# First loop of a fused graph network: from a pair of batches per step to one frame per batch

### What does this kernel compute?

```python
x = x + gnn0(layernorm(x), adj)      # masked attention of 8 heads of 32, relu, then @ Wo
x = x + ffn0(layernorm(x))           # gates = z @ gate_w, sinkhorn over all tokens, top tokens routed to experts
x = x + gnn1(adj, layernorm(x))      # two graph-attention layers, 4 heads of 128, then 1 head of 256
x = x + ffn1(layernorm(x))           # 8 experts mixed by a softmax

def gnn0(z, adj):                    # per batch
    q, k, v = heads(z @ Wq), heads(z @ Wk), heads(z @ Wv)
    s = where(adj, q @ k.T / sqrt(32), -inf)
    return relu(softmax(s) @ v) @ Wo
```

### Which lines change?

A *frame* belongs to one batch. Frame f runs the four score units of batch f, and in fixed slots between them: the normalisation, query/key and value products of batch f+1; the last two transposes and last three value products of batch f-1 and its `o_sb` and `oT`; and of batch f-2 the product with Wo, `x1`, moments, second normalisation and gate products. `near(i, g, d)` names batch f+d, and `has(d)` is true where it exists. There are 36 frames (four of them at the edges, without a batch of their own). The first unit's scores, the transposed z, the query/key and the value products use `big[0]`; the other three units' scores use `big[1]`. `masked`, `probs` and `probsT_*` are indexed by the unit instead of by the batch. The copy of x on GpSimd is gone in both loops; the residual input is loaded straight into `x_keep` by a DMA of its own (in the first loop a second load of x, in the second loop in place of the load to `x_in`). The weights are split after the first z. The number of products, exponentials and row maxima is the same.

```diff
+        def frames(frame, eng):
+            for f in range(-2, 2):
+                frame(f // 2, f % 2, lambda d, f=f: 0 <= f + d < B)
+            with eng.Fori(0, STEPS - 3) as r:
+                for g in range(2):
+                    frame(r + 1, g, lambda d: True)
+            for f in range(B - 4, B + 2):
+                frame(f // 2, f % 2, lambda d, f=f: 0 <= f + d < B)
...
         def _(sp):
+            def frame(i, g, has):
+                if has(1) and has(3):
+                    j, h = near(i, g, 1)
+                    sp.wait_ge(z_ready.sem, z_ready.now(j, h + 1))
+                    sp.wait_ge(mask_ready.sem, mask_ready.now(j, h + 1))
                     apart(sp)
+                    load(*near(i, g, 3))
+                if has(-2):
+                    rows = bass.ds((i - 1) * (2 * N) + g * N, N)
+                    sp.wait_ge(x1_ready.sem, x1_ready.now(i - 1, g + 1))
+                    sp.dma_start(tiles(x1_dram[rows, :]), x1[g][:, :, :]).then_inc(x1_stored[g].sem, 16)
+                if has(0):
+                    sp.dma_start(x_keep[g][:, :, :], tiles(x[i * 2 + g])).then_inc(xk_loaded[g].sem, 16)
...
         def _(pool):
-            def keep_x(i):
-                for g in range(2):
-                    pool.wait_ge(x_loaded[g].sem, x_loaded[g].now(i))
-                    pool.wait_ge(x1_ready[g].sem, x1_ready[g].before(i))
-                    apart(pool)
-                    nc.gpsimd.tensor_copy(x_keep[g][:, :, :], x_in[g][:, :, :]).then_inc(x_kept[g].sem, 1)
...
-                    if k == 0:
-                        keep_x2(s)
...
         def _(act):
+            def frame(i, g, has):
...
+                if has(0):
+                    unit_exps(0)
+                if has(1):
+                    act.wait_ge(z_turned.sem, z_turned.now(j, h + 1))
+                    nc.scalar.activation(zT_hi[h][:, :, :], z_turn(0), ACT.Copy, scale=SPLIT).then_inc(zT_ready.sem, 1)
+                if has(-1):
+                    keep_probs(p, q, 3)
+                if has(0):
+                    unit_exps(1)
+                if has(1):
+                    act.wait_ge(qk_made.sem, qk_made.now(j, h + 1))
+                    nc.scalar.activation(qT[h][:, :, :], big4(0)[:, 0:KD, :], ACT.Copy, scale=QSCALE / SPLIT ** 4)
+                    nc.scalar.copy(kT[h][:, :, :], big4(0)[:, KD:2 * KD, :]).then_inc(q_kept.sem, 1)
+                if has(0):
+                    keep_probs(i, g, 0)
+                    unit_exps(2)
+                if has(-2):
+                    act.wait_ge(z2_turned.sem, z2_turned.now(i - 1, g + 1))
+                    nc.scalar.activation(z2T_hi[g][:, :, :], work2(g), ACT.Copy, scale=SPLIT).then_inc(z2T_ready.sem, 1)
+                if has(1):
+                    act.wait_ge(v_made.sem, v_made.now(j, h + 1))
...
+                if has(0):
+                    keep_probs(i, g, 1)
+                    unit_exps(3)
+                if has(-1):
+                    act.wait_ge(o_turned.sem, o_turned.now(p, q + 1))
+                    nc.scalar.copy(oT[q][:, :, :], work2(q)).then_inc(oT_ready.sem, 1)
+                if has(0):
+                    keep_probs(i, g, 2)
...
         def _(pe):
+            def frame(i, g, has):
...
+                if has(0):
+                    scores(0)
+                if has(-1):
+                    turn_probs(p, q, 2)
+                if has(-2):
+                    pe.wait_ge(oT_ready.sem, oT_ready.now(i - 1, g + 1))
...
+                if has(-1):
+                    values(p, q, 1)
+
+                if has(0):
+                    scores(1)
+                if has(1):
...
+                    transposes(z_turn(0), z[h]).then_inc(z_turned.sem, 1)
+                if has(-1):
+                    turn_probs(p, q, 3)
+                    values(p, q, 2)
+                if has(1):
...
+                    pe.wait_ge(zT_lo_ready.sem, zT_lo_ready.now(j, h + 1))
...
+
+                if has(0):
+                    scores(2)
+                    turn_probs(i, g, 0, first=not has(-1))
+                if has(-2):
+                    pe.wait_ge(z2_ready.sem, z2_ready.now(i - 1, g + 1))
+                    transposes(work2(g), z[g]).then_inc(z2_turned.sem, 1)
+                if has(-1):
+                    values(p, q, 3)
+
+                if has(0):
+                    scores(3)
+                if has(1):
+                    pe.wait_ge(q_kept.sem, q_kept.now(j, h + 1))
...
+                if has(0):
+                    turn_probs(i, g, 1)
+                if has(-1):
+                    pe.wait_ge(o_ready.sem, o_ready.now(p, q + 1))
+                    transposes(work2(q), o_sb[q]).then_inc(o_turned.sem, 1)
+                if has(-2):
+                    pe.wait_ge(z2T_lo_ready.sem, z2T_lo_ready.now(i - 1, g + 1))
...
+                if has(0):
+                    if has(-2):
+                        pe.wait_ge(gates_kept.sem, gates_kept.now(i - 1, g + 1))
+                    values(i, g, 0)
...
         def _(v):
+            def frame(i, g, has):
...
+                if has(0):
+                    row_max1(0)
+                if has(-1):
+                    probs_low(p, q, 2)
+                if has(1):
...
+                    normalise(h, z[h], x_in[h], z_ready.sem)
+
+                if has(0):
+                    row_max1(1)
+                if has(-2):
...
+                if has(1):
+                    v.wait_ge(zT_ready.sem, zT_ready.now(j, h + 1))
+                    low_part(zT_lo[h][:, :, :], z_turn(0), zT_hi[h][:, :, :], SPLIT).then_inc(zT_lo_ready.sem, 1)
...
+                if has(-1):
+                    probs_low(p, q, 3)
+                if has(-2):
+                    v.wait_ge(x1_ready.sem, x1_ready.now(i - 1, g + 1))
+                    moments(link, g, x1[g], var2_ready.sem)
+
+                if has(0):
+                    row_max1(2)
+                if has(-2):
+                    v.wait_ge(rstd2_ready.sem, rstd2_ready.now(i - 1, g + 1))
...
+                    normalise(g, z[g], x1[g], z2_ready.sem)
+                if has(0):
+                    probs_low(i, g, 0)
+
+                if has(-1):
...
+                if has(0):
+                    row_max1(3)
+                if has(-2):
...
+                    low_part(z2T_lo[g][:, :, :], work2(g), z2T_hi[g][:, :, :], SPLIT).then_inc(z2T_lo_ready.sem, 1)
+                if has(1):
+                    v.wait_ge(v_hi_kept.sem, v_hi_kept.now(j, h + 1))
+                    low_part(v_lo[h][:, :, :], z_turn(0), v_hi[h][:, :, :], 1 / SPLIT).then_inc(v_lo_kept.sem, 1)
+                if has(0):
+                    probs_low(i, g, 1)
+                if has(-2):
+                    v.wait_ge(gates_made.sem, gates_made.now(i - 1, g + 1))
...
+                if has(2):
+                    v.wait_ge(x_loaded[g].sem, x_loaded[g].now(i + 1))
+                    moments(link, g, x_in[g], var_ready.sem)
```

More of the change, by code:

```diff
@@ L377, in store_x1, with load @@
[L377 to L387, removed]
+            def load(i, g):
+                sp.dma_start(x_in[g][:, :, :], tiles(x[i * 2 + g])).then_inc(x_loaded[g].sem, 16)
+                sp.dma_start(adj_in[g][:, :, :], tiles(adj[i * 2 + g])).then_inc(adj_loaded[g].sem, 16)
@@ L393, in _ @@
             sp.dma_start(gw_sb[:, :, :], gate_w[0].rearrange("(c p) n -> p c n", p=P)).then_inc(weights_in, 16)
[L394 to L404, removed]
+            frames(frame, sp)
             for g in range(2):
                 sp.wait_ge(x1_stored[g].sem, x1_stored[g].after_all(STEPS))
-                sp.wait_ge(gates_kept[g].sem, gates_kept[g].after_all(STEPS))
+            sp.wait_ge(gates_kept.sem, gates_kept.after_all(STEPS))
             sp.dma_start(ew_sb[:, :, :], expert_w.rearrange("(c p) k n -> p c (k n)", p=P)).then_inc(ew_loaded, 16)
@@ L521, in _, with inverse_root1 @@
[L521 to L533, removed]
+            def inverse_root1(i, g, ready, done):
+                pool.wait_ge(ready.sem, ready.now(i, g + 1))
+                nc.gpsimd.tensor_tensor(rstd[g][:, :], var[g][:, :], minus_half[:, :], ALU.pow).then_inc(done.sem, 1)
@@ L536, in _ @@
+            frames(frame, pool)
             pool.wait_ge(s_step, BM_COLMAX)
@@ L688, in _, with keep_probs @@
-            for g in range(2):
-                turned_z_hi(g, z_turned, zT_ready, 0, 1)
-            for g in range(2):
-                keep_qk(0, g)
-                keep_v_hi(0, g)
-            first_exps(0, 0)
-            first(0, False, 1)
-            with act.Fori(0, STEPS - 2) as i:
-                first(i + 1, True, i + 2)
-            first(STEPS - 1, True, None)
-            for g in range(2):
-                turned_z(g, z_turned, zT_ready, STEPS - 1, 2)
+            def keep_probs(i, g, u):
+                for h in range(2):
+                    n = 8 * g + 2 * u + h + 1
+                    act.wait_ge(turn_made.sem, turn_made.now(i, n))
```

(193 more changed lines are left out.)

372 lines of the change are left out of this document (79 added, 293 removed).

### What did one profiled run look like?

One profiled execution on the slowest core, in us unless ns is written; L12 is line 12 of the kernel. 1 busy time (PEld: TensorE's weight loads), 2 busy tenths in 40 slices (PEclk: granted clock), 3 DMA queues, 4 the chain that ended last, 5 costly groups with the idle time before them and its releaser, 6 DMA issues.

```text
span 2003.6 us, 40802 instructions
## 1 busy us (share of the span) xinstructions
PE 1657.8 (83%) x13504; PEld 1213.7 (61%) x13504; DVE 1460.1 (73%) x4436; ACT 1066.7 (53%) x3028; POOL 459.1 (23%) x376
## 2 busy tenths in 40 slices
PE   5889999899989980057989988998899889989987
PEld 4777777777777760036655665666566656656653
DVE  4887777878887778844777678677767776687666
ACT  3776666666776651034554455445545554554451
POOL 2121112111121101042223223322322232223220
PEclk9998899988999985569999999999999999999998
DMA  2111111211111114020111011101100110111000
GB/s 64 43 43 42 42 42 52 72 43 42 42 42 42 42 43 129 9 74 6 33 42 37 10 37 37 42 5 42 37 31 16 42 37 11 36 42 37 11 6 17
DMA packets 76799, 76.11 MB, mean 38 GB/s; under 512 B 6016, under 2 KB 75656, under 8 KB 76504
## 3 DMA queue, kind: packets, MB, share of 16 engines
q1 hardware_dynamic: 76472, 74.83, 11.6%
q0 software_dynamic: 288, 0.79, 0.1%
HBM read 49.87 MB, written 25.72 MB: 38 GB/s over the span
## 4 chain that ended last, share of the span: by engine, by line
PE 46%; DVE 31%; issue 12%; ACT 8%; DVEq 1%; POOL 1%; DMA 1%; POOLq 0%; SPq 0%; ACTq 0%
PE work L844 8%; PE big L1032 7%; PE big L844 5%; PE big L859 5%; PE turn L921 5%; DVE probs L1577 5%; PE big L888 3%; DVE masked L1294 3%; DVE acc L1607 3%; DVE hpre L1694 2%; ACT probs L630 2%; DVE z L1259 2%; PE turn L859 2%; DVE probsT_lo L1331 2%; PE big L1130 2%
## 5 line engine op out<-in xcount | busy, mean ns | idle before, releaser
L1607 DVE SCALAR_TENSOR_TENSOR acc<-big,coef_low,acc 128x256 f32<-128x256 f32 x512 | 246.8, 482 | 113.1 <-PE big L1032 102.2
L630 ACT ACTIVATE probs<-masked,negmax 128x256 f32<-128x256 f32 x512 | 253.7, 500 | 66.5 <-DVE negmax L1294 66.5
L503 POOL TENSOR_TENSOR rstd<-var,minus_half 128x2 f32<-128x2 f32 x96 | 67.2, 701 | 663.4 <-DVE var L1255 663.3
L921 PE MATMUL turn<-ident,probs 128*128 128x128 f32 x1024 | 171.8, 312 | 42.3 <-DVE probsT_lo L1331 40.4
L1294 DVE CUSTOM_DVE_ANT_0 masked<-big,mask_nm 128x256 f32<-128x256 f32 x512 | 186.1, 420 | 26.0 <-PE big L888 23.1
L1331 DVE SCALAR_TENSOR_TENSOR probsT_lo<-turn,probsT_hi 128x512 f16<-128x512 f32 x256 | 165.5, 684 | 34.9 <-ACT probsT_hi L673 30.7
L844 PE MATMUL work<-xl,probsT 128*128 128x128 f32 (+1 forms) x1280 | 188.1, 301 | 2.5 <-ACT probsT L788 1.5
L605 POOL TENSOR_TENSOR wide_masked<-wide,mask_ds 128x1024 f32<-128x1024 f32 x64 | 150.0, 2354 | 145.7 <-DVE negmax L1577 115.1
L844 PEld LDWEIGHTS work<-xl,probsT 128*128 128x128 f32 x1280 | 172.2, 195 | 17.2 <-ACT probsT L788 4.1
L921 PEld LDWEIGHTS turn<-ident,probs 128*128 128x128 f32 x1024 | 128.7, 158 | 85.9 <-DVE probsT_lo L1331 67.7
L630 ACT ACTIVATE probs<-probs,negmax 128x256 f32<-128x256 f32 x320 | 158.9, 499 | 39.3 <-DVE negmax L1577 37.7
(11 more groups left out here) (247 smaller groups left out, 3654.4 us busy)
## 6 DMA issues: line engine op xcount, KB each, us to landing
x_in<-in_x_dram SPq DMA_DIRECT2D x32, 256.0 KB, 3.4
adj_in<-in_adj_dram SPq DMA_DIRECT2D x32, 256.0 KB, 3.7
x_dram<-x SPq DMA_DIRECT2D x32, 256.0 KB, 2.1
z_dram<-z SPq DMA_DIRECT2D x32, 256.0 KB, 4.4
z<-z_dram SPq DMA_DIRECT2D x32, 256.0 KB, 3.3
x_in<-x_dram SPq DMA_DIRECT2D x32, 256.0 KB, 3.5
adj_in<-in_adj_t_dram SPq DMA_DIRECT2D x32, 256.0 KB, 4.3
out_dram<-acc SPq DMA_DIRECT2D x32, 256.0 KB, 2.1
```

The costliest lines, as they stand in the source:

```text
L630: ins = nc.scalar.activation(probs[g][:, j, :], source[:, j, :], ACT.Exp, bias=negmax[g][:, u, j:j + 1], scale=-1.0, accum_out=rowsum[g][: ...
L921: ins = nc.tensor.transpose(turned(h)[:, j, m, :], probs[g][:, 2 * h + j, m * P:m * P + P], ident[:, :])
L1607: ins = nc.vector.scalar_tensor_tensor(out=acc[g][:, t, :], in0=bank[m % 2][:, b * D:b * D + D], scalar=coef_low[g][:, t, 2 * two + b:2 * ...
```

### What were the times without the change?

| what | value |
|---|---|
| median of three runs | 2006.69 us |
| profiled execution: own time / span | 2005.45 us / 2003.6 us |
| TensorE (PE) busy | 1657.8 us, 83% |
| VectorE (DVE) busy | 1460.1 us, 73% |
| ScalarE (ACT) busy | 1066.7 us, 53% |
| GpSimd (POOL) busy | 459.1 us, 23% |
| mean granted TensorE clock, share of full speed | 0.926 |
| first loop ends at about | 752 us of the span |

### What did the forecast say?

TensorE was taken to bind the first loop, with frames staying at 22.1 us per batch; shorter edges and the second loop's lost copy gave 2006.7 - 5, about 2002 us. It predicted 2001 us, 8 times in 10 between 1966 and 2030.

### Faster or slower?

The edit cost 1.6% of the run time.

After the change the kernel takes 2040.12 us, median of four runs (2037.6 to 2042.08), against 2007.34 us for the kernel before, measured beside it. The ratio is 1.016, with a 95% interval of 1.0143 to 1.0178. The profiled execution took 2040.0 us, its span is 2038.3 us.

What follows compares the result with a forecast made beforehand.

Steps and rivals of the forecast that it cites:

- A batch needs 19.5 us of TensorE and 2.6 us of waits, 22.1 us, what it takes now.: First loop, one frame: 19.5 us of TensorE work plus 2.6 us of waits, 22.1 us, as a batch took before.
- The three waits on VectorE: First loop, per frame: TensorE loses about 0.7 us for zT_lo, 1 for the second z's transposes, 0.9 for the gates.
- The clock: First loop: a granted clock of 0.96, read from one 44.27 us step of two batches, with no change mentioned.
- The idle time before lies mostly at the step's end, in the serial tail.: First loop before: 4.8 us of TensorE idle per step, mostly at its end; perfect filling would return 2.4 us per batch.
- The edges are shorter by 3 us.: First loop's edges: about 3 us shorter, because the first scores need one batch's projections instead of two.
- The second loop gains 0 to 3 us by the copy taken from GpSimd.: Second loop: GpSimd loses a 1.2 us copy per step, mostly off the path, giving 0 to 3 us.
- The strongest way to slower: First loop: in-order coupling of four engines adds 0.7 us per frame, 22 us over 32, about 2026 us; slower by over 0.2%: 0.31.

### Why was the prediction wrong?

The prediction was 2001 us with a range of 1966 to 2030; the kernel took 2040 us. Of the miss of 39 us, 21 lie in the steady part of the first loop, 17 in its edges and the rest in the second loop. Either of the two larger parts alone would have left the time inside the range. Point by point:

- *A batch needs 19.5 us of TensorE and 2.6 us of waits, 22.1 us, what it takes now.* This is the step that failed. Over 26 batches a frame took 23.27 us: TensorE was busy for 19.8 us of it and waited for 3.5. The three waits on VectorE were named rightly and each was put too low: 1.4 us for the second z (forecast 1), 1.15 for the gates (0.9), 0.93 for zT_lo, the low half of the transposed z (0.7). They are 0.9 of the 1.2 us that the sum lacks. The other 0.3 us are in TensorE's busy time. The 19.5 us had been read from a step of the old trace (39.48 / 2 is 19.7) and so already held that step's time at half clock. A frame at full clock took 22.05 us, but that this is close to 22.1 is luck: it holds 18.5 us of work and 3.5 us of waits.
- *The clock.* The prediction took it from one step before, 0.96, without saying that it might change. That step is one of the calm ones: the mean of the steady part was 0.92, and a batch took 22.45 us there, not 22.1. After the change the mean is 0.94, so the clock as such did not get worse. What changed is what its stretches cost: in 21 of 26 frames it fell to half for 3.4 us shortly behind one of TensorE's two longest waits, and the frame became 1.5 us longer, 32 us in the steady part.
- *The main cause* is the order of VectorE's work in the frame. TensorE waits for VectorE 3.5 us per batch, where its idle time was 2.2 us before, and its clock falls behind these waits. Three runs show it. With three of VectorE's instructions moved ahead of longer work, nothing else changed, the waits fell from 90 to 27 us over 26 batches, 11 frames instead of 21 held a half-clock stretch, and the kernel took 1945.9 us against 2003.9 for the kernel before. With useless transposes put into the three waits instead, VectorE's order as in the change, no half-clock stretch was left in the steady part, and the kernel took 2001.2 us, 5 us less than the kernel before beside it, where the change as made is 33 us slower. With 0.9 us per frame of TensorE's work left out, the waits grew and the kernel took 2074.8 us, in one run. The Trainium skill's page "TensorE: Matmul & The Clock Gate", section "HAM oscillation — how this bites in real kernels", names idle gaps as what brings the clock back down. The traces here agree with that cause, but the gaps of its example, waits of 3 to 5 us for a DMA, are longer than the 1.4 us seen here; here the measurement decides. Whether the longest gap or the sum of the gaps counts, the runs do not separate.
- *The same stretches were there before.* The kernel before even spends more time at half clock in its steady part (88.7 us against 71.7). It pays less for it: most steps hold one stretch for two batches, in score units where ScalarE is busy throughout, and all further stretches together cost 8 us over 26 batches (583.7 - 13 x 44.27). What the one stretch of each step costs there was not measured; 1.1 us at most by the longer products in its chain (transposes 1.71 for 1.25 us, scores 1.59 for 1.09). So a batch before, at full clock, would take 21.6 to 22.1 us, an estimate from these rows, and the frame with 22.05 us is hardly better than that even at best. After, a stretch can fall where TensorE alone is waited for: in one frame of the trace the 12 value products took 2.67 for 1.32 us, all of it on the chain.
- *The idle time before lies mostly at the step's end, in the serial tail.* It does not. Of the 4.8 us in a step, 3.1 are waits for the low halves of the probabilities between the last units and 1.3 are waits for z between the first; behind the queries and keys of the next pair there is hardly any.
- *The edges are shorter by 3 us.* The wrong sign: counted by qT of batches 4 and 30 they are 13.9 us longer (12.6 by the first exponentials of these batches), 17 us off. The reason given holds, the first exponential starts 3.9 us earlier (33.9 against 37.8 us), but the end was left out of the sum. A batch's work is now spread over five frames, and after the last batch's units have run, two more frames have to drain, in series. From qT of batch 30 the end takes 78.9 us for 55.3; with useless transposes in the waits it still took 75.3, so at most 3.6 of the 23.6 us go with the clock behind the waits, and with the new loads in the old order it took 55.3, so it is not the loads. No run isolates the drain itself.
- *The second loop gains 0 to 3 us by the copy taken from GpSimd.* Nothing: 1248.1 us from the first reduction to the end, before and after, and with the loads alone put into the kernel before it took 2003.0 us against 2003.9.
- *The strongest way to slower was a further 0.7 us of coupling per frame, 2026 us.* In the steady part this came true: the waits are 0.9 us per batch longer than forecast. (By the prediction's own numbers the time would have been 2024.) The 0.3 us of busy time per batch and the edges took the kernel past it.

That the frame as such pays is shown by the run of 1945.9 us, 2.8% less than the kernel before. It moved zT_lo ahead of x1, the second normalisation ahead of row maximum 2, and the kept gates ahead of unit 1's low halves; TensorE did not yet wait for the instructions that these three passed. Its full-clock frames took about 19.6 us. So the slots are a good form, and the order within them took back the gain twice: once as waits, and again as the clock that fell behind them. How the 91 us between the two orders (58 us faster than the kernel before, against 33 us slower) divide between the two effects follows roughly from the frames: 2.4 us of the 3.0 us per batch are shorter full-clock frames, the rest is fewer stretches.

### What carries over to other kernels?

When work is spread over fixed slots, write down for each wait of the fullest engine what stands ahead of the awaited instruction on the other engine, and put the awaited one first: here three moves without a single new instruction were worth 91 us. Do not carry TensorE's clock over from the old trace; when idle time of TensorE moves, look at where its half-clock stretches fall and what waits for it there, over many steps and not in one. If the stretches fall on its critical chain and the waits cannot be shortened, filling them with useless products need not lengthen the chain: here 2.7 us of them per frame left it at 22.0 us. A deeper pipeline also has to be charged for its drain: count the frames after the last full one.

### What did the runs show of the hardware that was not expected?

- Less work on TensorE made the kernel slower: 0.9 us less per frame gave 2074.8 us (one run), and 2.7 us more, put into its waits, gave 2001.2 us. In between stood the change as made with 2040.1 us.
- Idle gaps of 0.9 to 1.4 us between stretches of dense work were enough for the granted clock to fall. With VectorE's three instructions moved ahead, no wait was over 0.5 us and it still fell in 11 of 26 frames. With the waits filled by useless transposes, what was left of them was at most 0.3 us, and it never fell in the steady part.
- The fall comes late: in all 21 cases 1.2 to 2.4 us after TensorE had resumed from a wait of 1.2 to 1.4 us. In one it was 2.0 us, after an idle gap of 1.39 us, and TensorE had been busy for all of the 2.0. The half clock so hits work that has nothing to do with the wait, and a chain of waits shows it only as products that take twice as long.
- The mean clock does not tell what the clock costs: 0.92 before and 0.94 after in the steady part, while each frame with a stretch lost 1.5 us after the change, and before it 44 us more at half clock than one stretch per step cost 8 us.
